# One core: context and weights laid out on the host, linear attention with exp of the raw rows and a clip on GpSimd

### What is the reference?

```python
def layer0(query, key, value, gamma, beta):      # key = value = ctx
    Q_phi = jax.nn.elu(query)
    K_phi = jax.nn.elu(key)
    KV = jnp.einsum('bnd,bne->bde', K_phi, value)
    Z = 1.0 / (jnp.einsum('bnd,bd->bn', Q_phi, K_phi.sum(axis=1)) + 1e-6)
    attn = jnp.einsum('bnd,bde->bne', Q_phi, KV) * Z[..., None]
    x = query + attn
    mean = jnp.mean(x, axis=-1, keepdims=True)
    var = jnp.mean(jnp.square(x - mean), axis=-1, keepdims=True)
    return (x - mean) * jax.lax.rsqrt(var + 1e-5) * gamma + beta

x = layer0(x, ctx, ctx, gamma, beta)   # linear attention
x = layer1(x, ctx, ...)   # self-attention, cross-attention with 16 heads, gelu
x = layer2(x, ctx, ...)   # attention with one head, sigmoid gate
x = layer3(x, ctx, ...)   # quantised self- and cross-attention, gated gelu
```

### What was edited?

The host now hands over four arrays: the context turned (features on the partitions, keys in the order of the rows' tiling), the context as rows padded to 128 partitions with a column of ones beside every row, `x` turned, and one array that holds all weights, biases and constants as they lie in SBUF. The output is stored turned and turned back on the host. The load phase and the list of weight transfers are gone, and so are the turning in linear attention, its store, and the turning at the end. In linear attention ScalarE takes exp of the raw rows, GpSimd clips it to between 0 and 1, VectorE forms elu, and the column of ones makes the product deliver the sum of elu in its last column. The ratios are formed for four items at a time. The second-layer attention loads the padded rows with one transfer for each item.

The new helper and the new linear attention (the old one stands above):

```diff
+def sweep_groups(engine, step, lag):
+    for n in range(8):
+        step(n, n, lambda k, n=n: k <= n, lambda k, n=n: (n - k) // 4)
+    with engine.Fori(1, B // 8) as i:
+        for r in range(8):
+            step(i * 8 + r, r, lambda k: k >= 0, lambda k, r=r: i * 2 + (r - k) // 4)
+    for n in range(B, B + lag):
+        step(n, n % 8, lambda k, n=n: n - k < B, lambda k, n=n: (n - k) // 4)
...
+def linear_attention(nc, m, w, ctx_rows):
     with ExitStack() as ctx:
+        sb, ps, sem = memory(nc, ctx, "l0_")
+        LOADS = 4
+        GROUP = 4
+        WIDE = GROUP * NQ
+        cn = [sb(f"cn{r}", [128, NJ, DX]) for r in range(LOADS)]
+        neg = [sb(f"neg{p}", [KP, NJ, D]) for p in range(2)]
+        phi = [sb(f"phi{p}", [KP, NJ, D]) for p in range(2)]
+        kv = [sb(f"kv{p}", [128, 2, D]) for p in range(2)]
+        qneg, qexp = sb("qneg", [128, TOK]), sb("qexp", [128, TOK])
+        den, inv = sb("den", [128, WIDE]), sb("inv", [128, WIDE])
+        kvp = ps("kvp", [128, 2, BANK])
+        ndp = ps("ndp", [128, 2, BANK])
+        ctx_loaded = [sem(f"ctx_loaded{r}") for r in range(LOADS)]
+        x_loaded, pack_loaded = sem("x_loaded"), sem("pack_loaded")
+        names = ("eps_set", "clipped", "exped", "phi_ready", "kv_done", "kv_copied", "ratio_done", "den_shifted",
+                 "den_inverted", "ratio_copied", "q_clipped", "q_exped", "q_ready")
+        (eps_set, clipped, exped, phi_ready, kv_done, kv_copied, ratio_done, den_shifted,
+         den_inverted, ratio_copied, q_clipped, q_exped, q_ready) = (sem(s) for s in names)
+        beat = sem("beat")
+        SLICES = 4
+        cut = PACKED // SLICES
         with nc.Block() as block:
             @block.sync
             def _(sp):
+                def step(n, r, live, group):
+                    q = r % LOADS
+                    if live(LOADS):
+                        sp.wait_ge(kv_done, n - LOADS + 1)
+                    sp.dma_start(cn[q][:, :, :].rearrange("p j d -> p (j d)"),
+                                 ctx_rows[bass.ds(n, 1)].rearrange("o p k -> (o p) k")).then_inc(ctx_loaded[q], 16)
+                    if live(1) and not live(2):
+                        sp.dma_start(m.x[:, :], w["x_turned"]).then_inc(x_loaded, 16)
+                    for k in range(SLICES):
+                        if live(LOADS + k) and not live(LOADS + k + 1):
+                            sp.dma_start(m.pack[:, cut * k:cut * (k + 1)], w["pack"][:, cut * k:cut * (k + 1)]
+                                         ).then_inc(pack_loaded, 16)
+                sweep_groups(sp, step, 0)
+                sp.wait_ge(pack_loaded, 16 * SLICES)
             @block.gpsimd
             def _(pool):
+                pool.memset(m.eps6[:, :], 1e-6).then_inc(eps_set, 1)
                 pool.memset(m.eps5[:, :], 1e-5)
                 pool.memset(m.round[:, :], ROUND)
+                def step(n, r, live, group):
+                    if live(0):
+                        p = r % 2
+                        wait_apart(pool, exped, n + 1, beat)
+                        pool.tensor_scalar(neg[p][:, :, :], neg[p][:, :, :], 1.0, 0.0, ALU.min, ALU.max
+                                           ).then_inc(clipped, 1)
+                sweep_groups(pool, step, 0)
             @block.tensor
             def _(pe):
+                def step(n, r, live, group):
                     p = r % 2
                     if live(2):
                         pe.wait_ge(phi_ready, n - 1)
                         if live(4):
+                            pe.wait_ge(kv_copied, 2 * (n - 3))
                         for j in range(NJ):
+                            last = pe.matmul(kvp[:, p, 0:DX], phi[p][:, j, :], cn[(r - 2) % LOADS][0:KP, j, :],
+                                             start=j == 0, stop=j == NJ - 1)
+                        last.then_inc(kv_done, 1)
                     if live(3):
+                        a, h = (r - 3) % GROUP, (r - 3) // GROUP % 2
+                        pe.wait_ge(kv_copied, 2 * (n - 2))
+                        if not live(4):
+                            pe.wait_ge(q_ready, 1)
+                        if a == 0 and live(2 * GROUP + 3):
+                            pe.wait_ge(ratio_copied, group(3) - 1)
                         for k in range(2):
+                            last = pe.matmul(ndp[:, h, WIDE * k + NQ * a:WIDE * k + NQ * a + NQ], kv[1 - p][:, k, :],
                                              m.qphi[:, tokens(n - 3)], start=True, stop=True)
                         last.then_inc(ratio_done, 1)
+                sweep_groups(pe, step, 3)
             @block.vector
             def _(dve):
+                def step(n, r, live, group):
                     p = r % 2
+                    if live(2) and not live(3):
+                        dve.wait_ge(x_loaded, 16)
+                        dve.tensor_scalar(qneg[:, :], m.x[:, :], 0.0, None, ALU.min).then_inc(q_clipped, 1)
+                    if live(3) and not live(4):
+                        dve.wait_ge(q_exped, 1)
+                        dve.scalar_tensor_tensor(out=m.qphi[:, :], in0=qexp[:, :], scalar=-1.0, in1=m.x[:, :],
+                                                 op0=ALU.add, op1=ALU.max).then_inc(q_ready, 1)
+                    if live(3):
+                        dve.wait_ge(kv_done, n - 2)
+                        if live(5):
+                            dve.wait_ge(ratio_done, n - 4)
+                        dve.tensor_copy(kv[1 - p][:, 0, :], kvp[:, 1 - p, 0:D]).then_inc(kv_copied, 1)
+                        dve.tensor_copy(kv[1 - p][:, 1, :], kvp[:, 1 - p, D:DX].to_broadcast([128, D])
+                                        ).then_inc(kv_copied, 1)
                     if live(1):
+                        q = (r - 1) % LOADS
+                        dve.wait_ge(clipped, n)
                         if live(3):
                             dve.wait_ge(kv_done, n - 2)
+                        dve.scalar_tensor_tensor(out=phi[1 - p][:, :, :], in0=neg[1 - p][:, :, :], scalar=-1.0,
+                                                 in1=cn[q][0:KP, :, 0:D], op0=ALU.add, op1=ALU.max
                                                  ).then_inc(phi_ready, 1)
+                    if live(7) and r % GROUP == 3:
+                        h = (r - 7) // GROUP % 2
+                        dve.wait_ge(den_shifted, group(7) + 1)
+                        dve.reciprocal(inv[:, :], den[:, :]).then_inc(den_inverted, 1)
+                        dve.wait_ge(den_inverted, group(7) + 1)
+                        dve.tensor_tensor(m.ratio[:, bass.ds((n - 7) * NQ, WIDE)], ndp[:, h, 0:WIDE], inv[:, :],
+                                          ALU.mult).then_inc(ratio_copied, 1)
+                sweep_groups(dve, step, 8)
             @block.scalar
             def _(act):
+                def step(n, r, live, group):
                     p = r % 2
                     if live(0):
+                        act.wait_ge(ctx_loaded[r % LOADS], transfers(n, r % LOADS, 1, LOADS))
                         if live(2):
                             act.wait_ge(phi_ready, n - 1)
+                        act.activation(neg[p][:, :, :], cn[r % LOADS][0:KP, :, 0:D], ACT.Exp).then_inc(exped, 1)
+                    if live(2) and not live(3):
+                        act.wait_ge(q_clipped, 1)
+                        act.activation(qexp[:, :], qneg[:, :], ACT.Exp).then_inc(q_exped, 1)
+                    if live(7) and r % GROUP == 3:
+                        h = (r - 7) // GROUP % 2
+                        if not live(8):
+                            act.wait_ge(eps_set, 1)
+                        act.wait_ge(ratio_done, n - 3)
+                        if live(8):
+                            act.wait_ge(den_inverted, group(7))
+                        act.activation(den[:, :], ndp[:, h, WIDE:2 * WIDE], ACT.Identity, bias=m.eps6[:, 0:1]
+                                       ).then_inc(den_shifted, 1)
+                sweep_groups(act, step, 8)
```

The loads in the second-layer attention, the store at the end, and the host's part:

```diff
+def full_attention(nc, m, ctx_rows, ctx_turned, first_f2):
@@ -1474,7 +1328,6 @@
         pair = lambda name, shape, d=F32: [sb(f"{name}{p}", shape, d) for p in range(2)]
         ROWS = 128
         HALVES = (0, 64)
-        PARTS = ((0, 112), (112, KP))
         cn, cn_loaded = first_f2.cn, first_f2.cn_loaded
         ct, ct_loaded = first_f2.ct, first_f2.ct_loaded
         ql = pair("ql", [128, 2, ROWS])
@@ -1519,9 +1372,9 @@
                         if live(3):
                             sp.wait_ge(o_done, n - 2)
                         for b in range(2):
-                            rows = ctx_in[bass.ds(2 * (n - 1) + b, 1)].rearrange("o (p j) d -> (o p) j d", j=NJ)
-                            for lo, hi in PARTS:
-                                sp.dma_start(cn[1 - p][lo:hi, b, :, :], rows[lo:hi]).then_inc(cn_loaded[1 - p], 16)
+                            sp.dma_start(cn[1 - p][:, b, :, :].rearrange("p j d -> p (j d)"),
```

(182 more changed lines are left out.)

205 lines of the change are left out of this document (10 added, 195 removed).

### Where does the old version spend its time?

The page is one execution under the profiler, slowest core; times in us unless marked ns, Lnnn a source line. Parts: engine busy times, 40 slices in busy tenths (PEclk is TensorE's granted clock), DMA queues, the critical chain, the costliest instruction groups (busy, mean ns, idle before and its releaser), DMA issues. The chain is left out here.

```text
span 2180.7 us, 60174 instructions
## 1 busy us (share of the span) xinstructions
PE 1809.3 (83%) x21413; PEld 1204.8 (55%) x21413; DVE 1487.3 (68%) x2389; ACT 1393.8 (64%) x2431; POOL 933.9 (43%) x1151
## 2 busy tenths in 40 slices
PE   3888665779899999999878878555899999999988
PEld 3888333336566656666634555232566666666653
DVE  3687579666666666666632323796588888888883
ACT  3777333437777777777734333433899999999963
POOL 0000065044544554454300000351788888888840
PEclk7899799879999999999979889656899999999999
DMA  7788100034444444444323995000111111111100
GB/s 212 220 260 253 36 1 0 29 72 90 98 98 92 98 99 97 91 99 98 72 86 109 285 267 157 0 0 29 43 45 42 42 42 42 42 42 42 42 1 17
DMA packets 72194, 190.43 MB, mean 87 GB/s; under 512 B 27792, under 2 KB 35200, under 8 KB 72128
## 3 DMA queue, kind: packets, MB, share of 16 engines
q1 hardware_dynamic: 67520, 164.98, 29.0%
q0 software_dynamic: 4608, 24.58, 2.9%
HBM read 127.13 MB, written 25.49 MB: 70 GB/s over the span
## 5 line engine op out<-in xcount | busy, mean ns | idle before, releaser
L1320 DVE TENSOR_REDUCE c_part<-c_mxp 128x2 f32<-128x1000 f32 x288 | 345.6, 1200 | 143.1 <-PE c_mxp L1196 142.7
L1264 ACT ACTIVATE c_e<-c_stp 125x896 f32<-125x896 f32 x384 | 346.5, 918 | 123.1 <-PE c_stp L1213 118.3
L1968 ACT ACTIVATE c_e<-c_sp,alpha 128x750 f32<-128x750 f32 x448 | 392.2, 892 | 17.0 <-PE c_sp L1913 17.0
L2004 DVE TENSOR_SCALAR c_ph<-c_e,c_inv 128x1500 f16<-128x1500 f32 x224 | 248.9, 1111 | 0.1
L1990 DVE TENSOR_SCALAR c_pt<-c_tp 125x768 bf16<-125x768 f16 x448 | 244.9, 549 | 2.0 <-PE c_tp L1926 0.5
L1926 PE MATMUL c_tp<-ident_h,c_ph 128*128 128x128 f16 x2688 | 223.9, 219 | 17.7 <-DVE c_pt L1990 16.1
L1926 PEld LDWEIGHTS c_tp<-ident_h,c_ph 128*128 128x128 f16 x2688 | 177.4, 98 | 103.5 <-DVE c_pt L1990 57.7
L1913 PE MATMUL c_sp<-c_ki,c_qb 128*128 128x375 bf16 x896 | 218.9, 326 | 11.8 <-ACT c_e L1968 11.3
L1120 POOL TENSOR_TENSOR c_qs<-c_topt,ident_ 7x384 f16<-7x384 f16 (+1 forms) x128 | 68.5, 553 | 288.4 <-DVE c_topt L1334 285.9
L1231 PE MATMUL c_pvp<-c_e,c_vx 125*32 125x168 f32 (+1 forms) x6144 | 173.8, 261 | 1.0 <-ACT c_e L1264 1.0
L1979 ACT ACTIVATE c_rounded<-c_pp,round,rdelta 128x500 f32<-128x500 f32 (+1 forms) x192 | 149.2, 777 | 34.6 <-PE c_pp L1902 20.9
(11 more groups left out here) (281 smaller groups left out, 3538.1 us busy)
## 6 DMA issues: line engine op xcount, KB each, us to landing
c_ct<-ctx_turned SPq DMA_DIRECT2D x64, 750.0 KB
ctx_turned<-l_ct POOLq DMA_DIRECT2D x32, 750.0 KB, 7.5
c_ks<-c_kh SPq DMA_DIRECT2D x512, 46.9 KB
f_ct<-ctx_turned SPq DMA_DIRECT2D x32, 750.0 KB
l_cn<-in_ctx SPq DMA_DIRECT2D x32, 672.0 KB
f_cn<-in_ctx SPq DMA_DIRECT2D x32, 672.0 KB
c_ks<-c_kl SPq DMA_DIRECT2D x256, 46.9 KB
l_cn<-in_ctx SPq DMA_DIRECT2D x32, 78.0 KB
```

Of the source, the lines that this page charges most:

```text
L1264: act.activation(e[:, j % (2 * GROUP), :].rearrange("p (a c) -> p a c", a=2), stp[0:KP, 2 * (j % 2):2 * (j % 2) + 2, 0:448], ACT.Exp, scal ...
L1320: dve.reduce_max(part[:, t:t + 5:4, k:k + 1], mxp[:, 0:2, 0:500], axis=AX.X).then_inc(piece_max, 1)
L1968: act.activation(e[t % E_BUFFERS][:, HALF * h:HALF * h + HALF] .rearrange("p (k c) -> p k c", k=2), sp_[:, 2 * h:2 * h + 2, 0:375], ACT.Ex ...
L2004: dve.tensor_scalar(ph[t % E_BUFFERS][:, 0:NK], e[t % E_BUFFERS][:, :], inv[:, t:t + 1], HALF_ROUND, ALU.mult, ALU.add).then_inc(p_ready, 1)
```

### How fast was the old version?

| what | before |
|---|---|
| three timed runs | 2173.2, 2174.7 and 2186.57 us |
| span of the profiled execution | 2180.7 us |
| TensorE busy (matmul) | 1809.3 us, 83% |
| VectorE busy | 1487.3 us, 68% |
| ScalarE busy | 1393.8 us, 64% |
| GpSimd busy | 933.9 us, 43% |
| moved by DMA | 190.43 MB, mean 87 GB/s |

### What was predicted before the run?

Linear attention's item was taken as bound by TensorE, GpSimd and the load-buffer loop, 3.9 us with waits. The front loses 91 us and the end about 2: 2174.7 - 93 gives 2082 us, 8 times in 10 between 2056 and 2112.

### What happened to the run time?

Faster: a run takes 5.3% less time than it did.

The kernel takes 2064.59 us after the change (median of four runs, 2059.13 to 2071.62) against 2177.99 us before (median of four runs, 2173.2 to 2186.57, the one taken beside the kernel after included): a ratio of 0.9467 with a 95% interval of 0.9425 to 0.951. The profiled executions have spans of 2069.8 and 2180.7 us, 110.9 us apart. The profiled one of after took 2071.62 us by its own time, the longest of its four runs.

What follows compares the result with a forecast made beforehand.

Steps and rivals of the forecast that it cites:

- No single engine fills the time; the work is chained by double buffers.: Linear attention before: two items pass from 149.45 to 160.47 us, 5.5 us each, transposing, copying, storing, exp, sums and products chained.
- An item of 3.9 us from TensorE, GpSimd and the four load buffers: Linear attention after: TensorE, GpSimd and the loop of load, exp, clip, product lie close together; with waits 3.9 us an item.
- TensorE's 3.5 us: Linear attention, one item: 2.85 us for the 24 pieces of the key-value product and 0.63 us for the ratio.
- VectorE, put at 2.6 us: Linear attention, one item: 1.76 us on VectorE and two short copies, about 2.6 us.
- GpSimd, estimated at 1.9 to 3.7 us: Linear attention, one item: the new clip of 1,536 columns, estimated from clips of 603 and 1,192 ns for 500 columns.
- 7 us to the first rows, 125 for the items, 5 for the weights, 7 to drain: 144 us: Front up to the token stage: 32 items of 3.9 us plus these terms; start near 144 instead of 235 us, 91 us gone.
- The 5 us for the weights: Front: 3.6 MB of packed weights on the rows' queue add about 5 us that the buffers do not hide.
- The other stages keep their work, so only the front and the last few us can move.: Stages after the front keep their work; only the first 235 us and the last few us of the tail can move.
- 2 us from the end without the turning: End of the kernel: leaving out the turning there takes away about 2 us more.
- The other side: VectorE and GpSimd hold each other up, the clip doubles to 7.3 us: Linear attention: 7.3 us an item makes the front 253 us and the time 2191 us; no chance of its own given.

### Why was the prediction right, and which steps missed?

The prediction said 2082 us, between 2056 and 2112; the kernel takes 2064.59 us. The profiled execution came down by 110.9 us where 93 us were forecast: 8.6 us of the difference lie in the front, 11.2 us in second-layer attention, which was forecast to stay, and 1.3 us at the end; cross-attention took 3.8 us more, for which the runs show no cause.

**The main cause.** The kernel is 113 us faster by the medians (2177.99 to 2064.59 us), and in the profiled executions 99.6 of 110.9 us come from the front, that is the load phase and linear attention up to the token stage, where the prediction had put 91 us. Linear attention's item (the mean spacing of the elu passes on VectorE) went from 6.37 to 3.81 us, 79.2 us in 31 spacings, which is the main cause, and the first elu pass starts 20.1 us sooner without the load phase. The spacing has no single cause; limits lay one behind the other. With the store of the turned context alone left out, the token stage started 28.1 us sooner; with the turning on TensorE and its copies on ScalarE out too, 6.3 us more; with VectorE's tree of additions, which sums elu over the rows, out too (the denominator then leaves out eleven twelfths of the sum), 38.0 us more, which brought the item to 4.06 us. The remaining 27.2 us are 19.5 us of the earlier start and 7.7 us of spacing that no run takes apart. The tree alone, with the store kept, gave nothing (236.6 against 235.4 us). Each of these kernels ran once, and two kernels with the same front differed by 3.4 us in it, so the 6.3 us are small against that and the 28.1 and 38.0 us are not. So the first limit was the store: with it the 16 DMA engines were busy for 0.83 of the time from 80 to 180 us, without it for 0.53, and TensorE's wait for rows fell from 46.7 to 25.3 us. That the store held up the loads by taking time of these engines, 30.0% from 25 to 235 us, fits this and is not shown by itself. The next limit was VectorE with its sums, 94.1 us busy of 100 once store and turning were out, and the last is TensorE, 66.5 us busy of 70 once the tree was out too.

**"No single engine fills the time; the work is chained by double buffers."** This is how the prediction read the kernel before. From two neighbouring items it took 5.5 us as the item, where the mean was 6.37 us, and it named no first limit. TensorE, VectorE and ScalarE were busy for 78 to 84 us of 100 (80 to 180 us) and the DMA engines for 0.83 of it; that the transfers went first was seen only when one thing was taken away at a time. The sum did not hang on it, since it went by the start of the token stage.

**An item of 3.9 us from TensorE, GpSimd and the four load buffers.** It measured 3.81 us. The loop of load, exp, clip, elu and product through the load buffers is part of it: with eight buffers ScalarE's wait for rows fell from 50.0 to 5.9 us, the item to 3.42 us, and the token stage started at 123.6 instead of 135.8 us. TensorE's 3.5 us measured 3.13 us in a steady stretch from 76 to 80 us (the ratio's 0.55 us overlap the products on both sides of it), and TensorE was 48.7 us busy of 50 with eight buffers. So the 0.4 us that the prediction allowed for waits, which it read from no row, were 0.7 us, and the nearness of 3.9 to 3.81 us is in part luck: two misses cancel. VectorE, put at 2.6 us, was busy for 2.9 us an item and was not the limit either. GpSimd, estimated at 1.9 to 3.7 us, took 2.14 us in the mean and was not full: 68.4 us busy of 135.8.

**7 us to the first rows, 125 for the items, 5 for the weights, 7 to drain: 144 us.** This sum was too long by 8 us. The first elu pass started at 8.4 us, the 31 spacings took 118.1 us with the weights' transfers in them, and the drain from the last pass took 9.3 us: 135.8 us. The 5 us for the weights were a term too many, since the item's measured spacing holds them, and 32 items were counted where 31 spacings lie between the first pass and the last.

**"The other stages keep their work, so only the front and the last few us can move."** This step failed. Second-layer attention went from 216.2 to 205.0 us. Its computing stayed the same, but its transfers took 72.2% of the 16 DMA engines' time, and the change brings the rows of an item in one transfer of 128 partitions in place of two, of 112 and 13. With the two transfers put back alone the stage took 212.1 us and the kernel 2079.02 us. With one transfer the stage took 205.0 and 205.1 us in two kernels, with two between 212.1 and 223.4 us in six. The rest of the 11.2 us lies within that variation and is not settled; nor is why a packet of the rows takes longer with two (386 against 265 ns), nor whether their number or their uneven sizes matter. That the turned context now comes from an input was not the reason: in three kernels that had this and still loaded the rows in two transfers, the stage took 212.5, 223.4 and 216.0 us. Linear attention's rows changed from two transfers to one in the same way: a packet of them took 337 ns with store, turning and tree out and 287 ns in the kernel after. What this gave there no run separates.

The Trainium skill, "DMA: Bandwidth & Descriptors", section "Rules for kernel authors", advises against two transfers to disjoint halves of the partitions and for one of 128 partitions. The trace agrees with the advice, though the parts here are 112 and 13 partitions and no halves: 116 us of the 16 DMA engines' time with one transfer against 157 us with two, for nearly the same bytes.

**2 us from the end without the turning.** From the end of the last addition to the tokens to the end of the span it was 6.2 us before and 2.8 us after, 3.4 us less.

**The other side: VectorE and GpSimd hold each other up, the clip doubles to 7.3 us.** The first half happened in both directions, on a smaller scale. An elu pass that started while a clip ran took 2.61 us, against 1.76 us in the median. The clip took 1.47 us at its shortest and 2.73 us beside an elu pass. In the steady stretch an elu pass runs from 77.73 to 79.49 us, and the clip that starts at 78.08 ends at 80.81 us, about 1.3 us after the elu pass. It is as if it had waited for the pass to end. The Trainium skill, "SBUF — State Buffer", section "SBUF: two separate sides", describes this as an exclusive lock of a port pair that VectorE, with two SBUF inputs, and GpSimd take in turn for a whole instruction; the trace agrees within 0.2 us (79.49 + 1.47 = 80.96 against 80.81 us). It cost no time in the steady stretch, where TensorE had no gap. Whether the longer clip cost time elsewhere, as a part of the loop through four load buffers, no run separates.

### What carries over to other kernels?

Take a stage with several nearly full limits apart one by one and in order: here a tree of sums was worth nothing while a store held up the loads, and 38.0 us once the store and the turning were gone. So what is removed cannot simply be added up; the forecast here was made from the work that is left to the fullest engine, with an allowance for waits, and missed the item by 0.1 us. When a change touches how a tensor is loaded, look at every stage that loads it: one transfer of 128 partitions instead of 112 and 13 moved a stage whose computing stayed the same.

### What did the runs show of the hardware that had not been expected?

Two transfers of 112 and 13 partitions kept the DMA engines busy for 157 us where one of 128 partitions took 116 us, for 44.73 and 45.28 MB with the same other transfers in the stage. And GpSimd's clip of 1,536 columns, 1.47 us alone, took 2.73 us beside an elu pass of VectorE with two inputs in SBUF, while a reciprocal of VectorE beside it left it at 1.47 us. The two cases differ in order too: the elu pass had started before the clip, the reciprocal 0.18 us after it.
